# Order of transposes, scores and attention product in the steady part of a graph attention layer

**Profile.** How to read it: one execution, slowest core, us unless ns; L and a number is a source line. 1 busy time by engine, 2 the same in 40 slices (tenths; PEclk the granted TensorE clock), 3 DMA queues, 4 the chain that set the end, 5 groups by cost and what they waited for, 6 DMA issues and landing times.

```text
span 263.5 us, 5778 instructions; the slowest of 8 cores (262.3 to 263.5 us)
## 1 busy us (share of the span) xinstructions
PE 252.3 (96%) x2084; PEld 205.8 (78%) x2084; DVE 206.0 (78%) x386; ACT 177.4 (67%) x649; POOL 61.2 (23%) x85
## 2 busy tenths in 40 slices
PE   7899999999999999999999999999999999989990
PEld 7678887887888878888887878888787888877760
DVE  2559999969869697987949598896959899899552
ACT  3658696898578492938759393856839675779523
POOL 1120100048630703013350522009800100201012
PEclk9999999999999999999999999999999999999997
DMA  6999001405130241303040110405200000200104
GB/s 155 280 320 299 25 4 51 110 0 133 30 101 0 59 113 42 92 0 92 0 132 0 44 51 0 133 0 124 79 2 1 13 29 0 82 1 4 40 2 159
DMA packets 11837, 18.48 MB, mean 70 GB/s; under 512 B 1440, under 2 KB 3488, under 8 KB 11808
## 3 DMA queue, kind: packets, MB, share of 16 engines
q1 hardware_dynamic: 11808, 18.10, 23.9%
HBM read 13.90 MB, written 4.19 MB: 69 GB/s over the span
## 4 chain that ended last, share of the span: by engine, by line
PE 84%; DVE 3%; DMA 3%; SPq 3%; ACT 3%; issue 2%; POOL 1%; POOLq 0%; DVEq 0%; ACTq 0%
PE kq_bank L710 29%; PE pT_bank L710 29%; PE pT_bank L786 11%; PE scores L771 6%; PE oy_bank L803 5%; DMA probs<-Wv 3%; PE scores L710 2%; ACT probs L417 1%; SPq L241 1%; SPq L245 1%; DVE probs L564 1%; DVE neg_max L550 1%; SPq L238 1%; PE kq_bank L803 1%; ACT rows L446 1%
## 5 line engine op out<-in xcount | busy, mean ns | idle before, releaser
L417 ACT ACTIVATE probs<-probs,neg_max 128x128 f32<-128x128 f32 x256 | 99.0, 390 | 5.0 <-DVE neg_max L550 5.0
L542 DVE TENSOR_TENSOR probs<-scores,mask_add 128x512 f32<-128x512 f32 x64 | 41.1, 684 | 21.6 <-PE scores L771 11.7
L564 DVE TENSOR_TENSOR probs<-probs,inv_sum 128x512 f32<-128x512 f32 x64 | 47.3, 739 | 2.2
L417 ACT ACTIVATION_READ_ACCUMULATOR probs<-probs,neg_max 128x1 f32 x256 | 48.3, 189 | 0.0
L427 ACT ACTIVATE probsT<-pT_bank 128x512 f32<-128x512 f32 x64 | 34.7, 594 | 17.4 <-PE pT_bank L786 17.3
L550 DVE TENSOR_REDUCE neg_max<-probs 128x4 f32<-128x512 f32 x64 | 40.7, 677 | 0.0
L410 ACT ACTIVATE k_all<-kq_bank,bias_cols 128x512 f32<-128x512 f32 x16 | 10.9, 684 | 44.1 <-PE kq_bank L710 44.1
L786 PE MATMUL pT_bank<-ident,probs 128*128 128x128 f32 x256 | 34.6, 277 | 0.5 <-ACT probsT L427 0.3
L786 PEld LDWEIGHTS pT_bank<-ident,probs 128*128 128x128 f32 x256 | 28.5, 140 | 5.4 <-issue 1.0
L339 POOL TENSOR_TENSOR var_eps<-mean_var,eps 128x1 f32<-128x1 f32 x12 | 2.3, 189 | 118.3 <-DVE mean_var L607 118.3
L710 PE MATMUL kq_bank<-xT_hi,wk_hi 128*128 128x512 f32 x64 | 25.6, 399 | 1.0 <-DVE xT_lo L520 0.9
(11 more groups left out here) (117 smaller groups left out, 438.7 us busy)
## 6 DMA issues: line engine op xcount, KB each, us to landing
rows<-x SPq DMA_DIRECT2D x16, 256.0 KB, 4.0
result<-rows SPq DMA_DIRECT2D x16, 256.0 KB, 2.3
x_raw<-xT SPq DMA_DIRECT2D x8, 256.0 KB, 3.1
probsT<-xT SPq DMA_DIRECT2D x4, 256.0 KB, 6.0
adj_in<-adj SPq DMA_DIRECT2D x16, 64.0 KB, 6.0
probs<-Wv SPq DMA_DIRECT2D x4, 256.0 KB, 8.7
rows<-xT SPq DMA_DIRECT2D x4, 256.0 KB, 8.4
probs<-Wk SPq DMA_DIRECT2D x2, 256.0 KB, 5.1
```

Source lines behind the costliest of these rows:

```text
L417: last = nc.scalar.activation(probs[two][:, h, :], probs[two][:, h, :], ACT.Exp, bias=neg_max[:, two, h:h + 1], accum_out=exp_sum[:, two, ...
L542: nc.vector.tensor_tensor(probs[u % 2][:, heads(i), :], scores[:, :, i * S:(i + 1) * S], mask_add[:, g % 2, i, :].unsqueeze(1).broadcast_t ...
L564: nc.vector.tensor_tensor(probs[two][:, heads(i), :], probs[two][:, heads(i), :], inv_sum[:, two, heads(i)].unsqueeze(2).broadcast_to([P, ...
```

**Starting point.**

- time, median of 3 runs: 266.12 us (266.07 to 266.16)
- the profiled execution's own time: 265.35 us
- its span, slowest core: 263.5 us (cores 262.3 to 263.5)
- TensorE (PE) busy: 252.3 us, 96%
- VectorE (DVE) busy: 206.0 us, 78%
- ScalarE (ACT) busy: 177.4 us, 67%
- GpSimd (POOL) busy: 61.2 us, 23%
- granted TensorE clock, mean of the core: 0.994
- TensorE's share of the chain that ended last: 84%
- normalisation, one batch (L564), mean: 0.739 us
- eviction of a fill (L588), one in a steady step: 0.68 us

**Reference program.**

```python
q = heads(x @ Wq + bq)            # x: (128 batches, 128 tokens, 512), 16 heads of 32
k = heads(x @ Wk + bk)
v = heads(x @ Wv + bv)
scores = jnp.einsum('bhqd,bhkd->bhqk', q, k) * scale
scores = jnp.where(mask[:, None] == 0, -jnp.inf, scores)
attn = jax.nn.softmax(scores, axis=-1)
out = jnp.einsum('bhqk,bhkd->bhqd', attn, v)
out = out.transpose(0, 2, 1, 3).reshape(b, s, D_MODEL)
return _layernorm(x + out @ Wo + bo)
```

**Patch.** In steps 3 to 13 TensorE's order behind K is no longer transposes 0 and 1, scores, transposes 2 and 3, Q, attention product, but transposes 0 and 1, Q, transposes 2 and 3, scores, attention product. Steps 1, 2 and 14 keep their order. Q (of every unit) goes to oy_bank and the attention product of units 1 to 13 to kq_bank, with the waits that go with it. VectorE evicts Q ahead of the masks, takes the attention output between the two halves of them, and evicts both fills between the normalisations of their own step; ScalarE takes the attention output ahead of the exponentials.

```diff
--- before.py
+++ after.py
@@ -181,7 +181,7 @@
 
             if b < FINAL - 1:
                 return pT_bank[slot][:]
-            return (kq_bank[:], oy_bank[:])[b - FINAL + 1] if b <= FINAL else scores[:, b - FINAL - 1, :]
+            return (oy_bank[:], kq_bank[:])[b - FINAL + 1] if b <= FINAL else scores[:, b - FINAL - 1, :]
 
         def oT_cells(u):
             return oT_hi[:, u % OT_SLOTS, :], oT_lo[:, u % OT_SLOTS, :]
@@ -193,13 +193,13 @@
         def ot_bank(u, half=None):
             if half == 1:
                 return scores[:, HC - 1, :]
-            return oy_bank[:] if u < LAST - 1 else kq_bank[:]
+            return kq_bank[:] if 0 < u < LAST - 1 else oy_bank[:]
 
         def ot_cols(half):
             return slice(0, TOK) if half is None else slice(half * TOK // 2, (half + 1) * TOK // 2)
 
         def qk_bank(u, which):
-            return oy_bank if (u, which) == (0, Q) else kq_bank
+            return oy_bank if which == Q else kq_bank
 
         def row_slot(b):
             return b % ROW_SLOTS
@@ -483,9 +483,12 @@
                     k_out(u + 1)
                 for i in range(GB):
                     probsT_out(u - 1, i)
+                if 2 < u < LAST - 1:
+                    oT_high(u - 1)
                 exps(u, 0)
                 exps(u, 1)
-                oT_high(u - 1)
+                if u in (2, LAST - 1):
+                    oT_high(u - 1)
                 exps(u, 2)
                 exps(u, 3)
                 if u == 2:
@@ -654,8 +657,6 @@
                 xT_low(1, c)
             oT_low(0)
             for u in range(2, LAST):
-                if u > 2:
-                    evict(u - 1, B)
                 for b in o_batches(u - 1):
                     moments_of(b)
                     mean_and_variance(b)
@@ -664,16 +665,29 @@
                 if u == FINAL + 1:
                     for b in range(FINAL, NB):
                         rows_low(b)
-                masked_maxima(u, 0)
-                masked_maxima(u, 2)
-                q_out(u + 1)
-                oT_low(u - 1)
-                normalise(u, 0)
-                normalise(u, 1)
+                if u == 2:
+                    masked_maxima(u, 0)
+                    masked_maxima(u, 2)
+                    q_out(u + 1)
+                    oT_low(u - 1)
+                elif u < LAST - 1:
+                    q_out(u + 1)
+                    masked_maxima(u, 0)
+                    oT_low(u - 1)
+                    masked_maxima(u, 2)
                 if u < LAST - 1:
+                    normalise(u, 0)
                     evict(u, A)
+                    normalise(u, 1)
+                    evict(u, B)
                     normalise(u, 2)
                     normalise(u, 3)
+            masked_maxima(LAST - 1, 0)
+            masked_maxima(LAST - 1, 2)
+            q_out(LAST)
+            oT_low(LAST - 2)
+            normalise(LAST - 1, 0)
+            normalise(LAST - 1, 1)
             masked_scores(LAST, 0)
             masked_scores(LAST, 1)
             maxima(LAST, 0)
@@ -735,15 +749,15 @@
                     last.then_inc(done, 1)
 
             def k_of(u):
-                if u == 1:
-                    pe.wait_ge(k_ready, 1)
-                elif u > 1:
-                    pe.wait_ge(q_ready, u)
+                upto(pe, k_ready, u)
+                if u >= 4:
+                    pe.wait_ge(o_lo_ready, u - 2)
                 project(u, K, k_done)
 
             def q_of(u):
-                if u > 0:
-                    pe.wait_ge(k_ready, u + 1)
+                upto(pe, q_ready, u)
+                if u == 3:
+                    pe.wait_ge(o_lo_ready, 1)
                 project(u, Q, q_done)
 
             def v_of(b, u, slot):
@@ -791,9 +805,10 @@
                 g, c = divmod(u, KC)
                 pe.wait_ge(v_ready, GB * (g + 1))
                 if u == 0:
-                    pe.wait_ge(q_ready, 1)
+                    pe.wait_ge(q_ready, 3)
                 else:
                     pe.wait_ge(o_lo_ready, u)
+                    pe.wait_ge(k_ready, min(u + 3, NU))
                 if u == LAST - 1:
                     pe.wait_ge(y_added, FINAL)
                 for i in range(GB) if half is None else (2 * half, 2 * half + 1):
@@ -856,10 +871,16 @@
                     attention_out(0)
                 probs_transposed(u - 1, 0)
                 probs_transposed(u - 1, 1)
-                scores_of(u)
-                probs_transposed(u - 1, 2)
-                probs_transposed(u - 1, 3)
-                q_of(u + 1)
+                if u in (1, 2, LAST - 1):
+                    scores_of(u)
+                    probs_transposed(u - 1, 2)
+                    probs_transposed(u - 1, 3)
+                    q_of(u + 1)
+                else:
+                    q_of(u + 1)
+                    probs_transposed(u - 1, 2)
+                    probs_transposed(u - 1, 3)
+                    scores_of(u)
                 if u > 1:
                     attention_out(u - 1)
                 if u == LAST - 1:
```

**Forecast.** The prediction took TensorE to bound the steady part, busy 252.3 us of a 263.5 us span. It summed 266.1 - 1.5 (steady steps) + 1.2 (step 14) = 265.8 us, range 264.3 to 267.2.

**Outcome.** The edit cost 0.89% of the run time.

The changed kernel takes 268.04 us (median of 6 runs, 267.29 to 268.57), beside 265.68 us for the kernel before on the same chips (265.07 to 266.16). The ratio is 1.0089, with a 95% interval of 1.0064 to 1.0113: about 2.4 us slower, and above the predicted range (264.3 to 267.2 us).

What follows compares the result with a forecast made beforehand.

Steps and rivals of the forecast that it cites:

- Steady steps shorter by 0.14 us each, 1.5 us in all: TensorE, 11 steps from u = 3 to 13: two borders between matmul kinds go, one comes; 0.09 to 0.18 us saved each.
- The border behind the last Q matmul: TensorE, last Q matmul to attention product: 0.32 us start to start where a Q matmul alone takes 0.23; 0.09 saved.
- the price of a border: TensorE, scores to transposes: scores' 1.17 us against the product's 1.08, the 0.09 between read as upper price of what goes.
- Scores next to the product: TensorE, new neighbours in the reordered steps: an added cost at an unknown price between nothing and 0.09 us.
- No stalls in the steady steps: VectorE works until about 0.7 us into the next step, yet transposes find their probabilities about 0.9 us early.
- The rival: Longer VectorE chain; second transpose group waits 0.2 us in each of ten steps: 267.8 us; slower by over 0.2%: 0.28.
- About 1.2 us lost once in step 14: Return to old order: VectorE backlog until about 3.4 us delays masks and Q's eviction, so the last scores wait.
- The sum: Whole-kernel forecast: 266.1 us before, less 1.5 in the steady steps, plus 1.2 in step 14, giving 265.8 us.

**Why the prediction was wrong.**

The kernel became slower by 0.9% because of one step, the one that returns to the old order. There VectorE, which still had normalisations and the moments and results of two finished batches to do, came to the masks 2.1 us later than before the change. The last scores wait for the eviction of Q behind those masks, so TensorE stood idle for 2.99 us instead of 0.90, and on six of eight cores the granted clock fell from 2.4 to 1.2 GHz (1.00 to 0.50 in the profile) and made the work behind the wait cost another 2.7 us on the slowest. The wait alone took back what the steady steps had gained; the lower clock made the kernel slower. With the idle time filled by small matmuls and everything else as changed, the kernel took 266.01 us (ratio 1.0024); with VectorE's work for three finished batches moved out of the way it took 263.75 us (ratio 0.9939).

- **Steady steps shorter by 0.14 us each, 1.5 us in all.** Right, a little more: 15.15 us became 15.00, and 1.83 us came off in the 11 steps on seven of eight cores. The border behind the last Q matmul, said to lose 0.09 us, lost 0.08. The rest was not read right in its place: the prediction took the 0.09 us by which the scores' 1.17 us exceed the product's 1.08 for the price of a border, but the scores keep their 1.17 us next to the product; what went was 0.06 us of the transposes that used to follow them. Scores next to the product cost nothing extra (1.11 us to the next start, as before). That the middle of the estimate, 0.14 us, came out is in part luck.
- **No stalls in the steady steps, although scores start 4.6 us into them.** Right on seven of eight cores: VectorE waits 1.05 us for the scores of step 6, and TensorE's list of waits on the slowest core holds none for an eviction or a normalisation in steps 3 to 13. The rival, a longer VectorE chain that stalls each of these steps by 0.2 us, did not happen; but once, on one core, transposes waited 0.41 us for an eviction behind a normalisation of 2.38 us, and the 11 steps there took 165.58 us, not 164.94. With VectorE's backlog moved away, five of eight cores had such a step.
- **About 1.2 us lost once in step 14, where the masks slip from 2.2 to 3.4 us into the step.** The mechanism was right, and this term was mis-sized: the masks slipped to 4.31 us and the last scores by 2.09. The normalisations ended 1.0 us into the step, not 0.7, and the moments and results of two batches took 3.28 us (223.59 to 226.87), not 2.7. They had taken about 3.3 us before the change as well (from 222.86 to about 226.1). The row that the estimate went by showed only where they end, not where they begin. On the two cores that kept their clock, the stretch from step 14 to the end grew by 2.0 us, so this wait alone cancels the 1.83 us gained.
- **What was left out: the price of the idle time itself.** The sum counted a wait as the time waited. In the kernel before, the granted clock stayed at 1.00 from 226 to 242 us on all cores, across 0.90 us of idle time in step 14, and nothing in the sum asked what a longer wait would do. On the slowest core the 3.98 us of work behind it took 6.69 us. This is the step that failed, and it is the larger term: the changed kernel with its idle time filled kept a granted clock of 1.00 on all eight cores and measured about 1.7 us less, by the two ratios, which lies in the range. It was still 0.24% slower than the kernel before (0.05 to 0.42), not faster as forecast. The spans of the slowest cores in the profiled executions differ by the whole 2.7 us (266.3 and 263.6); why the medians differ by less stays open. The sum also began at 266.1 us, the median of three runs, where six have 265.68.
- Holding up VectorE by 2.4 us in the kernel before, with the old order throughout, made it 4.5 us slower, with 2.98 us of idle time and the same fall on six of eight cores. So the fall belongs to the idle time, not to the denser order. The Trainium skill, "TensorE: Matmul & The Clock Gate", Part 1, describes this gate: the half rate is the default state, and activity is what lifts it. The trace of the slowest core agrees, with 1.00 while TensorE is busy, and 0.50 late in the idle time and for about six busy microseconds behind it; two cores stayed at 1.00 across the same idle time.
- Evicting the last Q 2.4 us earlier in the changed kernel gave 266.14 us, 0.3% above the kernel before. The idle time only shrank to 1.85 us, since the scores also wait for the masks to leave their banks, and where the clock held, the time won came back as 1.08 us of waiting for a normalisation. From step 14's masks on, VectorE has hardly any slack: masks 2.1 us later made the stretch from step 14 to the end 2.0 us longer, whether the last scores came 9.9 or 8.8 us into the step.

**What to carry to other kernels.**

When an order is shifted so that another engine finishes its work later, look at the step where the shift ends: there the backlog has no later step to hide in. Take the length of that backlog from its first row to its last, and ask of every wait of TensorE that grows what the granted clock did behind the longest wait so far. A wait that cannot be avoided can be filled with matmuls whose result is not read (here that won back about 1.7 us), but it does not give back the wait itself. It is better to move the work that causes it (here a further 2.3 us, by the two ratios, and 0.6% faster than before the change).

**What the runs showed of the hardware.**

The same idle time did not do the same on every core. In the profiled execution of the changed kernel, with 2.99 us of it, cores 2 and 6 kept 1.00, cores 0, 3 and 4 lost part (a mean of 0.79 from 230 to 238 us), and cores 1, 5 and 7 were near half rate over the same stretch (0.57 to 0.60). With 1.85 us (the last Q evicted earlier), four of eight fell; with 0.90 us (the kernel before, and the changed one with the backlog moved), none. What sets apart the cores that fall is not shown. As the time is that of the slowest core of eight, a fall that hits a part of the cores is paid in nearly every run: in each of the six runs of the changed kernel at least one core has a mean clock of 0.980 or less, and they lie between 267.29 and 268.57 us.

The fall can also come after work has resumed: on core 3 of the changed kernel the last scores start at 233.26 us, the granted clock is 1.00 up to 233 us, 0.94 from 233 to 234, and 0.50 only from 234 to 237.

What a fall costs depends on the slack of the engine behind it. The four cores that fell with the last Q evicted earlier had the same mean clock from 230 to 238 us as cores 0, 3 and 4 above, 0.79. Those three lost 1.6 us by it, the four only 0.2 to 0.4: there TensorE has time to spare, as on the neighbouring core 2, which kept its clock and waited 1.08 us for a normalisation.
